# The residual add after cross-attention on GpSimd, with new step lists, in a decoder layer on eight cores

### What is the reference?

```
x = layernorm(x + linear_attention(x, Wq, bq, Wk, bk, Wv, bv, Wo, bo))
x = layernorm(x + softmax_attention(x, ctx, ctx))     # 32 query heads, 8 key/value heads, 16 wide
x = layernorm(x + ffn(x))                             # H = 512, I = 2048

def ffn(x):
    gate, up = h_bitlinear(x, w_gate), h_bitlinear(x, w_up)
    return h_bitlinear(silu(gate) * up, w_down)

def h_bitlinear(x, w):                                # Hadamard transform, 8-bit rows, ternary weights
    return act_quant(fwht(x)) @ weight_quant(w).T
```

### Which lines change?

Who adds, and the order of the steps.

VectorE's `s_out` ends with the multiplication, which waits until the add of the tile before has read `att`. A new GpSimd step `s_out` makes the add, after the multiplication of its tile and after `d_norm` has read the buffer of `r2` that it writes. All five step lists are replaced. The bytes loaded are the same.

```diff
 # VectorE, s_out
                     after(dve, norm_step, i, 1)
+                    after(dve, r2_made, i - 1)
                     nc.vector.tensor_tensor(att[:, :].rearrange("p (h d) -> p h d", h=NH), o[:, :, 0:HD],
...
-                    after(dve, norm_step, i, 2)
-                    nc.vector.tensor_tensor(r2[:, i % 2, :], att[:, :], y1[:, n, t, :], ALU.add).then_inc(r2_made.sem, 1)
 # GpSimd
+                def s_out(self, i):
+                    n, t = divmod(i, LT)
+                    after(pool, norm_step, i, 2)
+                    after(pool, y2_made[i % 2], i // 2 - 1)
+                    nc.gpsimd.tensor_tensor(r2[:, i % 2, :], att[:, :], y1[:, n, t, :], ALU.add).then_inc(r2_made.sem, 1)
 # GpSimd's list
-                x_prep@0 x_bo@0 x_o.1@0 x_pad.0@0 x_pad.1@0 s_copy@1 x_prep@1 x_bo@1 x_o.1@1
-                x_pad.0@1 x_pad.1@1 d_ln@0 d_ln@1 c_dn@0 d_ln@2 c_dn@1 d_ln@3 c_dn@3 c_dn@2
+                x_prep@0 x_bo@0 x_bo@1 x_o.1@0 x_pad.0@0 s_copy@1 x_pad.1@0 x_pad.0@1 x_pad.1@1
+                x_prep@1 x_o.1@1 s_out@0 d_ln@0 s_out@1 d_ln@1 s_out@2 c_dn@0 d_ln@2 c_dn@1 s_out@3 d_ln@3 c_dn@3
+                c_dn@2
 # SyncE's list, the loads
-                l_ff.0.2@0 l_ctx@0 l_ff.0.3@0 l_o@0 l_ff.1.0@0 l_x@0 l_ff.1.3@0 l_ctx@1 l_xT.1@1 l_ff.1.2@0 x_kst@0
-                l_ff.1.1@0 l_x@1 x_stack.0.0@0 ...
+                l_ff.0.2@0 l_ctx@0 l_xT.0@1 l_ff.0.3@0 l_o@0 l_had@0 l_x@0 l_xT.1@1 l_ff.1.0@0 l_x@1 l_ff.1.1@0 l_ctx@1
+                l_ff.1.3@0 l_ff.1.2@0 x_kst@0 x_stack.0.0@0 ...
 # TensorE's list, its end
-                c_zT.0@3/1 c_zT.1@3/0/2 c_H.0@3/1 c_H.1@3/2 c_dT.1@2/0 c_H.0@2/3 c_H.1@2/1 c_dn@3/9/43 c_dn@2/4/2
+                c_zT.0@3/0 c_zT.1@3/3/5 c_H.0@3/1 c_H.1@3/3 c_dT.1@2/0 c_H.0@2/2/8 c_H.1@2/0 c_dn@3/6 c_dn@2/9
 # VectorE's list, tile 3
-                c_norm@1 s_out@3 d_ln@3
+                s_out@3 c_norm@1 d_ln@3
```

More of the change, by code:

```diff
@@ L171, in decoder_layer @@
         orders = {
-            "sp": """l_xT.0@0 l_k.0@0 l_k.1@0 l_v@0 l_k.3@0 l_xT.1@0 l_k.2@0 l_q@0 l_ff.0.0@0 l_ff.0.1@0 l_xT.0@1
-                l_ff.0.2@0 l_ctx@0 l_ff.0.3@0 l_o@0 l_ff.1.0@0 l_x@0 l_ff.1.3@0 l_ctx@1 l_xT.1@1 l_ff.1.2@0 x_kst@0
-                l_ff.1.1@0 l_x@1 x_stack.0.0@0 x_stack.0.1@0 x_stack.1.0@0 x_stack.1.1@0 t_load.2.0@0 l_had@0
-                t_load.2.1@0 t_load.2.2@0 t_load.2.3@0 s_mT@0 x_kst@1 x_stack.0.0@1 x_stack.0.1@1 s_mT@1
-                x_stack.1.0@1 x_stack.1.1@1 s_mT@2 c_q.0@0 c_q.1@0 s_mT@3 c_q.0@1 c_q.1@1 c_store@0 c_store@1 c_q.0@3
-                c_q.1@3 c_q.0@2 c_q.1@2 c_store@3 c_store@2""",
@@ L178, in decoder_layer @@
[L178 to L198, removed]
@@ L199, in decoder_layer @@
-            "act": """x_k.3@0 t_abs.0.0@0 t_abs.0.1@0 t_abs.0.2@0 x_q.3@0 t_abs.0.3@0 t_sign.0.0@0 t_sign.0.1@0
[L200 to L204, removed]
+            "sp": """l_xT.0@0 l_k.0@0 l_k.1@0 l_v@0 l_xT.1@0 l_k.3@0 l_k.2@0 l_ff.0.1@0 l_q@0 l_ff.0.0@0 l_ff.0.2@0
+                l_ctx@0 l_xT.0@1 l_ff.0.3@0 l_o@0 l_had@0 l_x@0 l_xT.1@1 l_ff.1.0@0 l_x@1 l_ff.1.1@0 l_ctx@1
+                l_ff.1.3@0 l_ff.1.2@0 x_kst@0 x_stack.0.0@0 x_stack.0.1@0 t_load.2.0@0 x_kst@1 t_load.2.1@0
+                t_load.2.2@0 t_load.2.3@0 x_stack.1.0@0 x_stack.1.1@0 s_mT@0 x_stack.0.0@1 x_stack.0.1@1 s_mT@1
+                x_stack.1.0@1 x_stack.1.1@1 s_mT@2 c_q.0@0 c_q.1@0 s_mT@3 c_q.0@1 c_store@0 c_q.1@1 c_store@1 c_q.0@3
+                c_q.1@3 c_q.0@2 c_q.1@2 c_store@3 c_store@2""",
@@ new lines, in decoder_layer @@
+            "pe": """x_k.0@0/3 x_k.1@0 x_v.0@0/0 x_v.1@0 x_v.2@0 x_k.2@0 x_k.3@0 x_v.3@0 x_q.0@0/1 x_q.1@0 x_q.2@0
+                x_q.3@0 x_v.0@1/0 x_v.1@1 t_sum.0@0/11 x_o.0@0/1 x_o.1@0 x_k.0@1/3 x_k.1@1 x_k.2@1 x_k.3@1 x_v.2@1
+                x_v.3@1 x_q.0@1/3 t_sum.1@0/6 x_q.1@1 s_max.0@0/0 x_q.2@1 x_q.3@1 s_max.1@0/2 s_max.2@0/0/6
+                s_max.3@0/2 s_max.4@0/1/4 x_o.0@1/3/20 s_max.5@0/0 s_max.6@0/2 s_max.7@0/1 x_o.1@1 s_mT@0/5/5
+                s_max.0@1/2 s_max.1@1/3 s_max.2@1/1 t_sum.2@0/5 s_scores.0@0/0 s_scores.1@0/3 s_max.3@1/2
+                s_scores.2@0/0/5 s_pv.0@0/7/1 s_scores.3@0/2 s_scores.4@0/0 s_pv.1@0/6/2 s_scores.5@0/3/3 s_max.4@1/2
+                s_max.5@1/3/2 s_max.6@1/0 s_pv.2@0/7 s_max.7@1/2 s_scores.6@0/3/9 s_scores.7@0/0/4 s_mT@1/9
+                s_max.0@2/1 s_max.1@2/3/6 s_max.2@2/0 s_pv.3@0/6 s_max.3@2/2/4 s_max.4@2/0/2 s_scores.0@1/3/5
+                s_scores.1@1/1 s_max.5@2/2 s_out@0/0 s_scores.2@1/3 s_scores.3@1/2 s_max.6@2/1 s_scores.4@1/3
+                s_max.7@2/0 s_pv.0@1/9 s_pv.1@1/7 s_mT@2/11 s_scores.5@1/2 s_max.0@3/1 s_scores.6@1/0 s_scores.7@1/3
+                s_max.1@3/2 s_pv.2@1/6 s_pv.3@1/4 d_hT@0/6 s_scores.0@2/3 s_max.2@3/0 s_out@1/1 s_scores.1@2/3
+                d_hx@0/9 s_scores.2@2/0 s_max.3@3/1 s_pv.0@2/8 s_scores.3@2/3 s_max.4@3/1 d_qx@0/8 s_max.5@3/0
+                s_max.6@3/3 c_gate.0@0/2 c_up.0@0/1 c_gate.1@0/0 d_hT@1/9 c_up.1@0/3 s_scores.4@2/1 d_hx@1/8
+                s_scores.5@2/0 s_scores.6@2/3 s_pv.1@2/9 s_scores.7@2/1/2 s_pv.2@2/8 d_qx@1/5 s_pv.3@2/10
+                c_gate.0@1/1 c_up.0@1/2 c_gate.1@1/0 c_up.1@1/3 c_dT.0@0/1 c_dT.1@0/2 c_dT.0@1/0 c_H.0@0/1 c_H.1@0/3
+                c_dT.1@1/2 c_Z.0@1/0 c_Z.1@1/2 s_out@2/1/8 s_max.7@3/0/6 c_zT.0@1/3 c_zT.1@1/1 s_mT@3/4 c_H.0@1/3
+                c_H.1@1/1 s_scores.0@3/0 c_dn@0/9/2 s_scores.1@3/0 s_scores.2@3/3/8 s_scores.3@3/2 s_scores.4@3/1
+                s_pv.0@3/4 s_pv.1@3/5 s_scores.5@3/3 s_scores.6@3/1 s_scores.7@3/0 c_dn@1/9 d_hT@2/11 s_pv.2@3/6
+                d_hx@2/8 s_pv.3@3/7 s_out@3/1 d_qx@2/4 c_gate.0@2/0 c_up.0@2/2/2 c_gate.1@2/1 d_hT@3/4 d_hx@3/11/10
+                c_up.1@2/0/4 d_qx@3/11 c_gate.0@3/3 c_up.0@3/2 c_gate.1@3/0 c_up.1@3/2 c_dT.0@3/1 c_dT.1@3/0
+                c_Z.0@3/2 c_Z.1@3/3 c_dT.0@2/2 c_zT.0@3/0 c_zT.1@3/3/5 c_H.0@3/1 c_H.1@3/3 c_dT.1@2/0 c_H.0@2/2/8
+                c_H.1@2/0 c_dn@3/6 c_dn@2/9""",
@@ new lines, in decoder_layer @@
+            "act": """x_k.3@0 t_abs.0.0@0 t_abs.0.1@0 t_abs.0.2@0 x_q.3@0 t_abs.0.3@0 t_sign.0.0@0 t_sign.0.1@0
+                t_sign.0.2@0 t_sign.0.3@0 t_abs.1.0@0 t_abs.1.1@0 x_s0.0@0 x_s0.1@0 x_s1.0@0 x_s1.1@0 x_k.3@1
+                t_abs.1.2@0 t_abs.1.3@0 t_sign.1.0@0 t_sign.1.1@0 t_sign.1.2@0 x_q.3@1 t_sign.1.3@0 t_abs.2.0@0
+                t_abs.2.1@0 t_abs.2.2@0 s_mT@0 t_abs.2.3@0 x_s0.0@1 s_scores.0@0 s_scores.1@0 x_s0.1@1 s_scores.2@0
+                s_scores.3@0 x_s1.0@1 s_pv.0@0 s_scores.4@0 s_scores.5@0 t_sign.2.0@0 t_sign.2.1@0 s_pv.1@0 s_pv.2@0
+                s_scores.6@0 s_mT@1 s_scores.7@0 t_sign.2.2@0 t_sign.2.3@0 s_pv.3@0 x_s1.1@1 s_scores.0@1
@@ L205, in decoder_layer @@
                 s_scores.1@1 s_scores.2@1 s_scores.3@1 s_scores.4@1 s_pv.0@1 s_pv.1@1 s_mT@2 s_scores.5@1
                 s_scores.6@1 s_scores.7@1 s_pv.2@1 s_pv.3@1 d_hT@0 s_scores.0@2 s_scores.1@2 s_scores.2@2 d_round@0
-                s_scores.3@2 s_pv.0@2 d_qx@0 c_gate.0@0 d_hT@1 c_gate.1@0 s_scores.4@2 d_round@1 s_scores.5@2
+                s_pv.0@2 s_scores.3@2 d_qx@0 c_gate.0@0 d_hT@1 c_gate.1@0 s_scores.4@2 d_round@1 s_scores.5@2
                 s_scores.6@2 s_scores.7@2 d_qx@1 s_pv.1@2 s_pv.2@2 s_pv.3@2 c_gate.0@1 c_gate.1@1 c_dT.0@0 c_dT.1@0
@@ L210, in decoder_layer @@
                 s_scores.1@3 s_scores.2@3 s_scores.3@3 s_scores.4@3 s_pv.0@3 s_pv.1@3 s_scores.5@3 s_scores.6@3
-                d_hT@2 s_scores.7@3 d_round@2 s_pv.2@3 s_pv.3@3 d_qx@2 c_gate.0@2 d_hT@3 c_gate.1@2 d_round@3 d_qx@3
+                s_scores.7@3 d_hT@2 s_pv.2@3 s_pv.3@3 d_round@2 d_qx@2 c_gate.0@2 d_hT@3 c_gate.1@2 d_round@3 d_qx@3
                 c_gate.0@3 c_gate.1@3 c_dT.0@3 c_dT.1@3 c_Z.0@3 c_Z.1@3 c_zT.0@3 c_zT.1@3 c_dT.0@2 c_dT.1@2 c_round@3
@@ L215, in decoder_layer @@
                 t_quarter.0.2@0 t_quarter.0.3@0 x_o.1@0 x_norm.0@0 x_norm.1@0 x_r.0@0 x_r.1@0 x_s2.0@0 x_s2.1@0
[L216 to L229, removed]
+                x_k.3@1 x_v.3@1 t_abs.1@0 t_sum.1@0 t_quarter.1.0@0 t_quarter.1.1@0 t_quarter.1.2@0 x_sum@1 s_max.0@0
@@ new lines, in decoder_layer @@
+                s_max.1@0 x_q.3@1 x_ctx@1 t_quarter.1.3@0 s_max.2@0 s_max.3@0 s_max.4@0 s_max.5@0 s_max.6@0 s_max.7@0
+                x_o.1@1 s_mT@0 s_max.0@1 t_abs.2@0 x_norm.0@1 t_sum.2@0 s_max.1@1 s_max.2@1 x_norm.1@1 x_r.0@1
+                s_max.3@1 t_quarter.2.0@0 x_r.1@1 t_quarter.2.1@0 t_quarter.2.2@0 x_s2.0@1 s_max.4@1 s_max.5@1
+                s_max.6@1 s_max.7@1 t_quarter.2.3@0 s_mT@1 s_max.0@2 s_max.1@2 s_max.2@2 s_max.3@2 s_max.4@2 x_s2.1@1
+                s_max.5@2 s_out@0 s_max.6@2 s_max.7@2 d_ln@0 s_mT@2 s_max.0@3 d_norm@0 d_had@0 s_max.1@3 s_max.2@3
@@ new lines, in decoder_layer @@
+                s_out@1 d_hx@0 s_max.3@3 d_qx@0 d_ln@1 s_max.4@3 s_max.5@3 d_norm@1 d_had@1 s_max.6@3 c_up.0@0
+                c_up.1@0 d_hx@1 c_fly.0@0 d_qx@1 c_fly.1@0 c_fly.2@0 c_fly.3@0 c_up.0@1 c_up.1@1 c_H.0@0 c_H.1@0
```

(9 more changed lines are left out.)

### What did one profiled run look like?

How to read it: one execution, slowest core, us unless ns; L and a number is a source line. 1 busy time by engine, 2 the same in 40 slices (tenths; PEclk the granted TensorE clock), 3 DMA queues, 4 the chain that set the end, 5 groups by cost and what they waited for, 6 DMA issues and landing times.

```text
span 246.4 us, 4243 instructions; the slowest of 8 cores (242.5 to 246.4 us)
## 1 busy us (share of the span) xinstructions
PE 219.4 (89%) x1748; PEld 156.4 (63%) x1748; DVE 174.8 (71%) x274; ACT 144.5 (59%) x150; POOL 28.4 (12%) x30
## 2 busy tenths in 40 slices
PE   6599999999897977978999999999998979998691
PEld 6488887488773464554675655988546554888640
DVE  3260148986999699999999797565656767917644
ACT  0000845979764979999876675484965442564400
POOL 0000260559300040000000000000100000000000
PEclk9688888988997999999999999999999999999997
DMA  5999999994979941454500000031050100000742
GB/s 95 347 356 304 346 297 241 266 196 141 203 136 307 293 144 37 78 97 80 99 0 3 0 3 0 4 59 31 0 128 3 45 1 0 3 0 0 88 85 85
DMA packets 35290, 28.34 MB, mean 115 GB/s; under 512 B 30268, under 2 KB 31164, under 8 KB 33352
## 3 DMA queue, kind: packets, MB, share of 16 engines
q1 hardware_dynamic: 35104, 27.99, 44.8%
q10 hardware_dynamic: 168, 0.09, 0.1%
HBM read 19.62 MB, written 1.05 MB: 84 GB/s over the span
## 4 chain that ended last, share of the span: by engine, by line
DVE 35%; PE 32%; DMA 17%; issue 7%; ACT 5%; POOL 2%; ACTq 1%; POOLq 0%; SPq 0%; DVEq 0%
DVE mneg L1026 11%; DMA att<-in_L_attn_bo 11%; PE psum L649 8%; PE psum L678 7%; PE psum L710 4%; PE psum L552 4%; DVE up_mem L963 3%; DMA r<-in_L_attn_bo 3%; DMA ffn_mem<-ffn_mem 3%; ACT ffn_mem L718 3%; PE psum L670 2%; DVE y L1006 2%; DVE ffn_mem L1093 2%; PE psum L525 2%; POOL y L1185 1%
## 5 line engine op out<-in xcount | busy, mean ns | idle before, releaser
L1026 DVE TENSOR_REDUCE mneg<-psum 128x4 f32<-128x1024 f32 x32 | 37.8, 1213 | 1.9 <-PE psum L565 1.8
L718 ACT ACTIVATE ffn_mem<-psum 128x1024 f32<-128x1024 f32 (+2 forms) x24 | 20.8, 882 | 20.9 <-PE psum L670 8.2
L525 PE MATMUL psum<-x_mem,w_mem 128*128 128x256 f32 x96 | 26.7, 448 | 3.8 <-DMA w_mem<-in_L_attn_Wk 3.8
L525 PEld LDWEIGHTS psum<-x_mem,w_mem 128*128 128x128 f32 x96 | 21.7, 230 | 7.8 <-issue 4.0
L525 PE MATMUL psum<-OT,w_mem 128*128 128x256 f32 x96 | 24.3, 414 | 0.8 <-DVE x_mem L968 0.8
L525 PEld LDWEIGHTS psum<-OT,w_mem 128*128 128x128 f32 x96 | 19.7, 209 | 4.6 <-DVE x_mem L968 1.0
L721 ACT ACT_TABLE_LOAD x3 | 3.8, 1283 | 28.7 <-PE psum L531 25.3
L565 PE MATMUL psum<-kst,w_mem 96*128 96x256 bf16 x128 | 18.2, 272 | 2.0 <-DVE r L1000 1.3
L583 PE MATMUL psum<-w_mem,kst 98*128 98x512 bf16 x64 | 17.9, 380 | 2.3 <-DVE mneg L1026 1.6
L1108 DVE TENSOR_TENSOR ffn_mem<-ffn_mem 128x1024 f32<-128x1024 f32 x16 | 18.8, 1219 | 0.1
L935 DVE TENSOR_REDUCE ds<-psum 128x1 f32<-128x1024 f32 x8 | 9.8, 1223 | 11.0 <-PE psum L678 11.0
(11 more groups left out here) (142 smaller groups left out, 390.9 us busy)
## 6 DMA issues: line engine op xcount, KB each, us to landing
ffn_mem<-in_L_ffn_w_gate SPq DMA_DIRECT2D x4, 1024.0 KB, 17.6
up_mem<-in_L_ffn_w_up SPq DMA_DIRECT2D x4, 1024.0 KB, 22.2
up_mem<-in_L_ffn_w_down SPq DMA_DIRECT2D x4, 1024.0 KB, 7.4
w_mem<-in_L_attn_Wk SPq DMA_DIRECT2D x4, 256.0 KB, 8.6
w_mem<-in_L_attn_Wv SPq DMA_DIRECT2D x1, 1024.0 KB, 9.8
w_mem<-in_L_attn_Wq SPq DMA_DIRECT2D x1, 1024.0 KB, 11.9
w_mem<-in_L_attn_Wo SPq DMA_DIRECT2D x1, 1024.0 KB, 24.7
out<-r SPq DMA_DIRECT2D x4, 256.0 KB, 2.0
```

The costliest lines, as they stand in the source:

```text
L525: mm(region(u, n)[:, e * L:(e + 1) * L], wT[w][:, c, e * P:(e + 1) * P], xT[n][:, c, :], start=c == 0 and e % (BANK // L) == 0, stop=False ...
L718: return nc.scalar.activation(dst, src, ACT.Copy)
L1026: nc.vector.tensor_reduce(mneg[:, i % 2, GQ * g:GQ * (g + 1)], region(u, i).rearrange("p (h t) -> p h t", h=GQ), AX_X, ALU.max, negate=Tru ...
```

### How long did it take before?

| what | before |
|---|---|
| time, median of 2 runs | 249.72 us (249.62 to 249.81) |
| time of the profiled execution | 248.23 us |
| its span, slowest core | 246.4 us |
| TensorE busy | 219.4 us (89%) |
| VectorE busy | 174.8 us (71%) |
| ScalarE busy | 144.5 us (59%) |
| GpSimd busy | 28.4 us (12%) |
| chain that ended last, by engine | VectorE 35%, TensorE 32%, DMA 17% |
| granted TensorE clock, slowest core, mean | 0.946 |

### Faster or slower?

Change in run time: +1.6%.

| | before | after |
|---|---|---|
| time, median | 249.28 us (10 runs) | 253.43 us (11 runs, 251.59 to 254.3) |
| ratio, 95% interval | | 1.0156 (1.0117 to 1.0194) |
| time of the profiled execution | 248.23 us | 254.07 us |
| its span, slowest core | 246.4 us | 252.3 us |
| VectorE busy / GpSimd busy | 174.8 / 28.4 us | 173.0 / 33.6 us |

The account below looks back on a forecast made before the run. From about 66 us VectorE and TensorE were taken to share the limit, with loads bounding before. Sum: 249.7 - 2.1 (adds) + 0.4 (tile 3) - 2 (loads) + 2 (tail clock) = 248.0 us, range 243.5 to 253.5 us.

Parts of the forecast that it names:

- The new load order wins 2 us.: Head of the kernel: input rows and sequence 1's second half of columns load ahead of more weights, first attention tile earlier; 2 us won.
- Three adds of 0.69 us come off the path, 2.1 us.: VectorE, tiles 0 to 2: three of the four residual adds were expected to leave the path, saving 2.1 us.
- 1.4 us for the add on GpSimd, 0.4 us lost at tile 3.: GpSimd add estimated at 1.4 us; tile 3's statistics wait about 0.9 us longer, partly covered by the moved normalization, 0.4 us lost.
- Without the 43 spare matmuls the tail loses 2 us.: Ahead of the last products: TensorE idle about 4.5 us instead of 1.9; half clock adds 3.6 us, 2 us of it counted.
- The strongest way to the other side: Clock falls at the tail for both last products (7 us), later weights eat the loads' win: 255 us; slower had chance 0.17.

### Why was the prediction wrong?

The prediction forecast 248.0 us, 1.7 us less than the 249.7 us known then; the kernel takes 253.43 us against 249.28, ratio 1.0156 (1.0117 to 1.0194).

The main cause is in the new step lists; the add moved alone lengthened the kernel before by 1.1 ± 0.5 us. The lists leave TensorE without ready work at about 86 us, and it then runs at half clock. On the eight cores 3.9 of the 4.2 us of longer span lie between the residual add of sequence 1 (about 84 us) and tile 0's attention output. There TensorE waits 2.9 to 6.0 us for tile 1's queries, whose transposing DMAs the new list issues behind four reloads of the down weights, and its granted clock from 90 to 100 us is 0.50 to 0.76 instead of 1.00. Put into the kernel before, with the add on VectorE, this order and an early sum of the down weights lengthened that stretch from 29.3 to 36.1 us; the other stretches stayed within 0.1 us. How much of it the idle time costs, and how much the low clock behind it, was not separated.

It is not one entry, though. With the queries early again in the changed kernel, the wait moved to the sum of the down weights (2.2 to 7.1 us in two runs); with that later, to the transfer of tile 0's maxima (2.6 us), where the kernel before keeps TensorE busy with 49 spare matmuls. With these 49 alone left out, the kernel before had a clock of 0.55 to 0.84 there and spans 2.1 ± 0.5 us longer. With the queries early, the sum late, the 49 spare matmuls and the 43 of the tail all put back into the changed kernel, the stretch took 30.3 ± 0.5 us, so 2.9 of 3.9 us came back. The costs overlap and do not add. The spans of that repaired kernel are still 1.6 ± 0.5 us above those of the kernel before; the moved add may be a part of this, and the rest is unexplained.

Step by step:

- **"The new load order wins 2 us."** This step failed, and by itself turns the sign. The loads did come earlier: as a mean of the eight cores, the input add of sequence 0 on GpSimd starts at 41.3 us instead of 43.5. Little of it went on: the residual add behind it on VectorE starts at 46.3 us instead of 47.0, on two cores even later (49.49 us instead of 48.83 on one), as VectorE went through the ternary weights first. At the residual add of sequence 1 nothing is left of it (83.9 us instead of 83.3), and then come the 3.9 us of loss. The prediction read the head of SyncE's list, where loads moved forward, and not its middle, where tile 1's queries moved back behind four reloads. It also put the 49 spare matmuls missing there at nothing, without a reason; they are worth 2.1 us in the kernel before.
- **"Three adds of 0.69 us come off the path, 2.1 us."** Wrong. The prediction named both engines as busy from 115 to 145 us, VectorE 27.8 and TensorE 29.1 of 30 us, and still counted what leaves VectorE as won. With the add alone moved, the stretch from tile 0's attention output to tile 2's took 50.1 us instead of 50.2: on one core 1.38 us of adds left VectorE, and 1.33 us of waits for TensorE and ScalarE appeared.
- **"1.4 us for the add on GpSimd, 0.4 us lost at tile 3."** Near. The add took 1.33 us there, 1.92 times VectorE's 0.69 us, and the statistics of tile 3 started 0.85 us later behind the multiplication. With the add alone moved, the stretch from tile 2's attention output to the end grew by 0.3 us. The Trainium skill, page "GPSIMD Engine Reference", section "3.1 Elementwise — side-by-side cycle accounting", has a two-input add of 2048 columns at 1.96 times VectorE's time; the trace agrees with 1.92 at 512 columns.
- **"Without the 43 spare matmuls the tail loses 2 us."** The mechanism was right, the size was not. The clock fell on all eight cores, and the last 32 matmuls took 8.5 to 8.75 us against 7.07 us with the spares. But they also wait for transposing DMAs, and with the spares they started 1.1 to 1.6 us later: the stretch from tile 2's attention output to the end took 81.4 us without and 81.2 us with them. The term is about 0.2 us. Why the start came later stays open, but the spares alone do not explain it: in the repaired kernel above, with the same 43, the products started 3.5 to 3.7 us behind the last transform, as without spares, and at the full clock the second sixteen then waited 0.8 to 1.0 us for their own DMA.
- **The strongest way to the other side** named "later weights" and the clock at the tail. The clock was the right mechanism at the wrong place: the idleness that counts is at 86 us, in the middle of the kernel, where 49 spare matmuls were worth 2.1 us; at the tail 43 were worth 0.2 us.

The Trainium skill, page "TensorE: Matmul & The Clock Gate", section "HAM oscillation — how this bites in real kernels", describes waits for DMA between bursts of matmuls that send TensorE back to the low clock. The trace agrees: on the slowest core the granted clock is 0.50 behind a wait of 5.82 us for a DMA.

### What carries over to other kernels?

Read a change of an engine's list where an entry moves behind slow ones, not only where it moves forward: an engine that goes through its list in order stops at the first entry whose input is late, and undoing one such wait can uncover the next. Take work off a busy engine only after asking which other engine is as busy in that stretch; here 1.38 us of adds became 1.33 us of waits. Filler matmuls, the spare ones of this kernel, are worth their place ahead of a wait whose following products are on the path (2.1 us here), little where a transfer bounds the products anyhow (0.2 us), and they cost time behind a wait (33 of them up to 3.73 us).

### What did the runs show of the hardware that was not expected?

An idle time of much the same length did not always cost the clock. In front of the last products, behind 43 spare matmuls, TensorE stood idle for 2.3 to 2.7 us on eight cores of one run: seven ran the products at the full clock (7.07 us), one, with 2.55 us, did not (8.60 us). In the kernel before, with 1.9 to 2.4 us, two cores of eight fell. With 3.5 us and no spare matmuls all eight of the changed kernel fell.

A transposing DMA issued behind four loads of 1 MB, three of them still under way, landed 11.16 us after its issue began; four issued ahead of those loads landed after 5.1 us each (median).
